# Deeper buffers for weight, K, V and context tiles, with the transposed W_r held in two stages and prepared twice

### What does this kernel compute?

```
ffn(x):  xr = mu_r*x + (1-mu_r)*x_prev          # x_prev: x shifted by one row
         xk = mu_k*x + (1-mu_k)*x_prev
         r  = sigmoid(xr @ W_r)
         return r * (relu(xk @ W_k)**2 @ W_v)
attn(x): q, k, v = x @ w_q.T, x @ w_k.T, x @ w_v.T
         return softmax(causal(q @ k.T / 32)) @ v @ w_o.T     # one head of width 1024
x = x + 0.5*ffn(layernorm(x))
x = x + attn(layernorm(x))
x = x + 0.5*ffn(layernorm(x))
```

### What was edited?

The transposed weight `wrT` was held in SBUF through the whole kernel; now the first stage and the last each have their own (`wrT`, `wrT3`), and the last stage loads and transposes `f_wr` again ahead of its other work. The buffers `wl` go from 2 to 4, `Kb` from 2 to 3, `Vb` from 3 to 4 (four V tiles are then loaded ahead instead of three), and `ctxt` and `ctxf` of the stage with w_o from 2 to 3.

```diff
-    wrT = nc.alloc_sbuf_tensor("wrT", [128, 8 * 1024], BF16)
-    wl = [nc.alloc_sbuf_tensor(f"wl_{k}", [128, 1024], BF16) for k in range(2)]
+    wl = [nc.alloc_sbuf_tensor(f"wl_{k}", [128, 1024], BF16) for k in range(4)]
...
         for oc in range(8):
-            wli = wl[oc % 2]
-            g.dma("gpsimd", wli[:], w3[oc], writes=(f"WL{oc % 2}",),
-                  slot=g.slot(f"WL{oc % 2}"))
+            wli = wl[oc % 4]
+            g.dma("gpsimd", wli[:], w3[oc], writes=(f"WL{oc % 4}",),
+                  slot=g.slot(f"WL{oc % 4}"))
...
     st = contextlib.ExitStack()
+    wrT = st.enter_context(nc.sbuf_tensor("wrT", [128, 8 * 1024], BF16))
     wkT = st.enter_context(nc.sbuf_tensor("wkT", [128, 8 * 1024], BF16))
...
     Kb = [st.enter_context(nc.sbuf_tensor(f"Kb_{k}", [128, 8 * 512], BF16))
-          for k in range(2)]
+          for k in range(3)]
     Vb = [st.enter_context(nc.sbuf_tensor(f"Vb_{k}", [128, 4 * 512], BF16))
-          for k in range(3)]
+          for k in range(4)]
...
         for kbi in range(b + 1):
-            kkey = f"KB_{kbi % 2}"
-            g.dma("sync", Kb[kbi % 2].ap().rearrange("p (c s) -> p c s", s=512),
+            kkey = f"KB_{kbi % 3}"
+            g.dma("sync", Kb[kbi % 3].ap().rearrange("p (c s) -> p c s", s=512),
...
     def p2_prefV(b):
-        for kbi in range(min(3, b + 1)):
-            vkey = f"VB_{kbi % 3}"
+        for kbi in range(min(4, b + 1)):
+            vkey = f"VB_{kbi % 4}"
...
         for kbi in range(b + 1):
-            vkey = f"VB_{kbi % 3}"
-            if fh == 1 or kbi >= min(3, b + 1):
+            vkey = f"VB_{kbi % 4}"
+            if fh == 1 or kbi >= min(4, b + 1):
...
     ctxt = [st.enter_context(nc.sbuf_tensor(f"ctxt_{k}", [128, G1 * 1024], BF16))
-            for k in range(2)]
+            for k in range(3)]
     ctxf = [st.enter_context(nc.sbuf_tensor(f"ctxf_{k}", [128, 8 * S1], BF16))
-            for k in range(2)]
+            for k in range(3)]
...
     st = contextlib.ExitStack()
+    wrT3 = st.enter_context(nc.sbuf_tensor("wrT3", [128, 8 * 1024], BF16))
     wkT3 = st.enter_context(nc.sbuf_tensor("wkT3", [128, 8 * 1024], BF16))
...
-               wrT, "WRT", wkT3, "WKT3", wvT3, "WVT3", cnt3, mid=mid)
+               wrT3, "WRT3", wkT3, "WKT3", wvT3, "WVT3", cnt3, mid=mid)
...
+    prep_weight("f_wr", wrT3, "WRT3")
     p3b_load(0)
     if NT1 > 1:
         p3b_load(1)
     p3b_stats(0)
     p3b_nrm(0)
     p3b_fm(0)
     prep_weight("f_wk", wkT3, "WKT3")
```

More of the change, by code:

```diff
@@ L225, in trf @@
                 return last
-            g.node("tensor", trf, reads=(f"WL{oc % 2}", "IDB"),
+            g.node("tensor", trf, reads=(f"WL{oc % 4}", "IDB"),
                    writes=(f"PT{ptk}",))
@@ L681, in sf @@
                             qh[:, 512 * ic + 128 * s:512 * ic + 128 * s + 128],
-                            Kb[kbi % 2][:, 512 * ic:512 * ic + N],
+                            Kb[kbi % 3][:, 512 * ic:512 * ic + N],
                             start=(ic == 0), stop=(ic == 7))
@@ L745, in p2_prefV @@
     def p2_prefV(b):
-        for kbi in range(min(3, b + 1)):
-            vkey = f"VB_{kbi % 3}"
+        for kbi in range(min(4, b + 1)):
+            vkey = f"VB_{kbi % 4}"
             g.dma("gpsimd",
-                  Vb[kbi % 3].ap().rearrange("p (gr d) -> p gr d", d=512),
+                  Vb[kbi % 4].ap().rearrange("p (gr d) -> p gr d", d=512),
                   sv_t[kbi][:, :, 0:512], reads=("RG_V",), writes=(vkey,),
@@ L802, in avf @@
                 last = None
-                vb3 = Vb[kbi % 3].ap().rearrange("p (gr d) -> p gr d", d=512)
+                vb3 = Vb[kbi % 4].ap().rearrange("p (gr d) -> p gr d", d=512)
                 for s in range(4):
@@ L854, in p3a_A @@
     def p3a_A(i):
-        ck_ = f"CTXT_{i % 2}"
-        c3 = ctxt[i % 2].ap().rearrange("p (gr d) -> p gr d", d=1024)
+        ck_ = f"CTXT_{i % 3}"
+        c3 = ctxt[i % 3].ap().rearrange("p (gr d) -> p gr d", d=1024)
         g.dma("sync", c3, sctx_t1[i], reads=("RG_ctx",), writes=(ck_,),
               slot=g.slot(ck_))
-        ctxf3 = ctxf[i % 2].ap().rearrange("p (c s) -> p c s", s=S1)
-        tm_to_fm(c3, ck_, ctxf3, f"CTXF{i % 2}", G1, lambda gq: 128 * gq, cnt4)
+        ctxf3 = ctxf[i % 3].ap().rearrange("p (c s) -> p c s", s=S1)
+        tm_to_fm(c3, ck_, ctxf3, f"CTXF{i % 3}", G1, lambda gq: 128 * gq, cnt4)
     def p3a_B(i):
@@ L866, in p3a_B @@
               slot=g.slot(xk_))
-        cf = ctxf[i % 2]
-        cfk = f"CTXF{i % 2}"
+        cf = ctxf[i % 3]
+        cfk = f"CTXF{i % 3}"
         for gq in range(G1):
```

### What does the profiler show before the change?

The page is one execution under the profiler, slowest core; times in us unless marked ns, Lnnn a source line. Parts: engine busy times, 40 slices in busy tenths (PEclk is TensorE's granted clock), DMA queues, the critical chain, the costliest instruction groups (busy, mean ns, idle before and its releaser), DMA issues.

```text
span 2450.5 us, 28759 instructions; the slowest of 8 cores (2427.7 to 2450.5 us)
## 1 busy us (share of the span) xinstructions
PE 1824.2 (74%) x9295; PEld 881.6 (36%) x9458; DVE 934.8 (38%) x1308; ACT 659.1 (27%) x946; POOL 347.5 (14%) x367
## 2 busy tenths in 40 slices
PE   2578888863698999767778788867489447888886
PEld 1333333322344444333334343423244233333332
DVE  2366777613112100054435233410022336677661
ACT  2332222213333333311231222232022033322221
POOL 1123322211000000000000101011100012232221
PEclk9999999985799999888999999989799759999998
DMA  7411110127323111165435443232578541111001
GB/s 177 66 69 70 69 70 35 50 84 176 86 103 122 68 70 69 69 193 176 138 112 172 129 131 128 95 105 84 152 257 296 206 69 69 69 69 69 35 37 67
DMA packets 109456, 264.11 MB, mean 108 GB/s; under 512 B 4720, under 2 KB 49920, under 8 KB 109312
## 3 DMA queue, kind: packets, MB, share of 16 engines
q0 software_dynamic: 42112, 140.52, 19.4%
q1 hardware_dynamic: 67200, 121.75, 15.0%
HBM read 197.24 MB, written 83.89 MB: 115 GB/s over the span
## 4 chain that ended last, share of the span: by engine, by line
PE 67%; DMA 14%; ACT 7%; issue 5%; DVE 4%; POOL 1%; ACTq 0%; POOLq 0%; DVEq 0%; SPq 0%; PEldq 0%
PE mm L310 19%; PE big L807 10%; PE big L327 7%; PE big L377 7%; PE mm L679 7%; DMA Kb<-S_K 4%; PE big L573 3%; PE big L876 3%; ACT pTs L795 3%; PE mm L342 2%; PE mm L396 2%; PE pt L223 2%; DMA wl<-f_wk 2%; ACT xnf L283 2%; DMA wl<-f_wr 1%
## 5 line engine op out<-in xcount | busy, mean ns | idle before, releaser
L807 PE MATMUL big<-Vb,pTs 128*128 128x512 bf16 x1027 | 252.5, 400 | 116.7 <-ACT pTs L795 63.3
L679 PE MATMUL mm<-Kb,qblk 128*128 128x512 bf16 (+3 forms) x1130 | 246.8, 378 | 60.1 <-DMA Kb<-S_K 51.8
L223 PE MATMUL pt<-idb_sb,wl 128*128 128x128 bf16 x576 | 72.8, 306 | 211.6 <-DMA wl<-a_wq 43.5
L377 PE MATMUL big<-wvT,relu 128*128 128x512 bf16 x768 | 170.9, 379 | 35.9 <-POOL relu L366 35.9
L807 PEld LDWEIGHTS big<-Vb,pTs 128*128 128x128 bf16 x1056 | 102.5, 101 | 254.8 <-issue 157.3
L679 PEld LDWEIGHTS mm<-Kb,qblk 128*128 128x128 bf16 x1152 | 113.8, 102 | 192.5 <-issue 84.5
L366 POOL TENSOR_TENSOR relu<-relu 128x512 bf16<-128x512 bf16 x128 | 160.7, 1257 | 86.9 <-ACT relu L363 85.9
L816 DVE TENSOR_SCALAR ctxsb<-big,liv 128x512 bf16<-128x512 f32 x64 | 48.1, 751 | 299.8 <-PE big L807 294.6
L692 DVE TENSOR_SCALAR srow<-mm 128x512 f32<-128x512 f32 (+3 forms) x114 | 74.9, 657 | 169.8 <-PE mm L679 169.7
L223 PEld LDWEIGHTS pt<-idb_sb,wl 128*128 128x128 bf16 x576 | 55.7, 137 | 229.0 <-issue 229.0
L310 PE MATMUL mm<-xn2f,wqT 128*128 128x512 bf16 x496 | 125.9, 418 | 15.5 <-ACT xn2f L283 14.8
(11 more groups left out here) (125 smaller groups left out, 2345.3 us busy)
## 6 DMA issues: line engine op xcount, KB each, us to landing
Kb<-S_K SPq DMA_DIRECT2D x36, 1024.0 KB, 6.4
Vb<-S_V POOLq DMA_DIRECT2D x72, 512.0 KB, 4.2
x<-x SPq DMA_DIRECT2D x8, 2048.0 KB, 12.6
S_x<-x POOLq DMA_DIRECT2D x8, 2048.0 KB, 8.0
x1t<-S_x SPq DMA_DIRECT2D x8, 2048.0 KB, 11.2
x1c<-S_x SPq DMA_DIRECT2D x8, 2048.0 KB, 8.9
S_x<-x1c POOLq DMA_DIRECT2D x8, 2048.0 KB, 9.3
x2c<-S_x SPq DMA_DIRECT2D x8, 2048.0 KB, 9.1
```

The source lines that it names most:

```text
L223: last = e.transpose(pt[ptk][:, 128 * ic:128 * ic + 128], wli[:, 128 * ic:128 * ic + 128], idb[:])
L377: last = e.matmul(big[sl][:, 512 * h:512 * h + 512], relu_b[:, S * ic + 128 * m:S * ic + 128 * m + 128], wvT[:, 1024 * ic + 512 * h:1024 * ...
L679: last = e.matmul(mm[k][:, 0:N], qh[:, 512 * ic + 128 * s:512 * ic + 128 * s + 128], Kb[kbi % 2][:, 512 * ic:512 * ic + N], start=(ic == 0 ...
L807: last = e.matmul(acc_ap(s), pTs4[s][kbi][:, 128 * j:128 * j + 128], vb3[:, j, :], start=(kbi == 0 and j == 0), stop=(kbi == b and j == jmax))
```

### How long did it take before?

| what | value |
|---|---|
| time, median of 3 runs | 2451.74 us (2449.38 to 2454.0) |
| the profiled execution's own time | 2452.0 us |
| its span on the slowest core | 2450.5 us |
| TensorE matmul busy | 1824.2 us (74%) |
| VectorE, ScalarE, GpSimd busy | 934.8, 659.1, 347.5 us |
| chain that ended last: PE, DMA, ACT | 67%, 14%, 7% |
| one load of a K tile, 1024 KB | 6.4 us from issue to landing |
| one load of half a V tile, 512 KB | 4.2 us |

### What was predicted before the run?

TensorE was taken to set the pace nearly throughout, so the gain is its waits for loads, less work put ahead of the last stage: 2452 - 27 - 4 - 30 - 8 - 12 + 20 = 2391 us, between 2365 and 2430.

### Faster or slower?

Run time went down by 3.1%.

The changed kernel took 2374.16 us (median of 9 runs) against 2451.83 us: a ratio of 0.9687, 95% interval 0.9676 to 0.9697, some 77 us faster. The forecast was 2391 us, in a range of 2365 to 2430.

The account below looks back on a forecast made before the run.

Parts of the forecast that it names:

- The weight loads free of other traffic: f_wk and f_wv, first and last stage: four loads in flight cut 3.06 us a tile to 2.1, 15 us each, 30 together.
- The weights between: a_wq, a_wk, a_wv and a_wo: DMA already at 0.87 to 0.91, so four buffers give little, 12 us over the four.
- The first stage: First feed-forward stage: 15 us saved on f_wk and f_wv, and 8 us where the DMA is already busy.
- The second preparation of f_wr: Last stage: preparing f_wr ahead of its first transposes loses 20 us with four weight buffers, 30 us with two.
- The attention: Attention stage: third K buffer saves 27 us of TensorE's K waits, fourth V buffer 4 us; the 16.9 us K wait stays.
- The 4 us for V: Attention stage: with V buffers modulo 4 one of two other V waits goes, 4 us; the last block's 11.0 us stays.
- The context buffer: Stage with w_o: the third context buffer gives nothing.
- The other side: Slower case: weight loads not sped, 30 us paid in last stage, K waits only move; about 2465 us, chance of slower 0.06.

### Why was the prediction right, and which terms were mis-sized?

**The main cause.** The kernel is 77 us faster mainly because four weight tiles are in flight instead of two. Four weight buffers alone, on the kernel before, gave a ratio of 0.973, 66 us; the full change with the weight buffers put back to two took as long as before (1.0003). The third K buffer is worth another 35 us in the attention (703.0 us without it, 667.6 with it), and more than half of that is paid back: the second preparation of f_wr costs 20.6 us in the last stage, and the third context buffer between 1 and 5 in the w_o stage.

**The weight loads free of other traffic: right.** The forecast took 15 us for f_wk and f_wv in the last stage, from 3.06 us a tile to 2.1. With the buffers alone that stage fell by 16.2 us (517.2 to 501.0). The reason shows in the time from issue to landing of these loads, first before (1959 to 2008 us) and then after (1903 to 1936 us):

```profile
DMA to landing us min/median/max: 3.4/4.3/5.2
```

```profile
DMA to landing us min/median/max: 4.2/5.3/7.0
```

One load takes longer with four in flight, 5.3 us against 4.3, but twice as many are on the way. From the first tile's transposes to the last's it is 15 steps in 42.9 us before (1964.01 to 2006.95) and in 26.0 us after (1908.30 to 1934.25): 2.86 and 1.73 us a step. The Trainium skill, "DMA: Bandwidth & Descriptors", section "Rules for kernel authors", advises for overlapping loads with compute to issue a load early and to wait for it late, so that its fixed setup cost overlaps. The trace agrees in that a longer landing time went with a shorter step; how much of a landing time is a fixed cost no run here shows.

**The weights between, the largest miss.** The forecast gave 12 us to a_wq, a_wk, a_wv and a_wo together, because four buffers give little where the DMA is already busy at 0.91. The q/K/V stage alone gained 19.9 us and the w_o stage 6.5 (185.2 to 178.7, buffers alone). The forecast's reason held for a_wq, whose last transposes ended 40.2 us after the stage's first load before and 39.3 after (slowest cores). It was wrong to stretch it over a_wk and a_wv, where the DMA had room: its share was 0.71 before and 0.99 after (columns: length, PE, PEld, DVE, ACT, POOL, granted clock, DMA share, GB/s).

```profile
593.00:642.00 49.00, 15.66 (x126) 11.90 (x124) 14.67 (x35) 16.72 (x19) 7.40 (x14) 0.50 0.71 148
```

```profile
566.00:599.00 33.00, 13.59 (x122) 10.39 (x121) 14.18 (x34) 16.17 (x18) 6.34 (x12) 0.58 0.99 204
```

Transposes of these two weights before, from the timeline:

```profile
593.47 2.17 PE L223 MATMUL pt<-idb_sb,wl 128*128 128x128 bf16 x16 [0.25 <-ACT xn2f L283]
599.96 1.01 PE L223 MATMUL pt<-idb_sb,wl 128*128 128x128 bf16 x8 [4.32 <-DMA wl<-a_wk]
...
641.74 1.01 PE L223 MATMUL pt<-idb_sb,wl 128*128 128x128 bf16 x8 [1.60 <-DMA wl<-a_wv]
```

and after:

```profile
565.87 0.61 PE L222 MATMUL pt<-idb_sb,wl 128*128 128x128 bf16 x8 [0.65 <-ACT xn2f L282]
567.03 0.61 PE L222 MATMUL pt<-idb_sb,wl 128*128 128x128 bf16 x8 [0.55 <-ACT xn2f L282]
567.94 0.61 PE L222 MATMUL pt<-idb_sb,wl 128*128 128x128 bf16 x8 [0.31 <-ACT wkTa L228]
569.10 0.61 PE L222 MATMUL pt<-idb_sb,wl 128*128 128x128 bf16 x8 [0.55 <-ACT wkTa L228]
573.67 1.01 PE L222 MATMUL pt<-idb_sb,wl 128*128 128x128 bf16 x8 [3.97 <-DMA wl<-a_wk]
...
598.84 1.01 PE L222 MATMUL pt<-idb_sb,wl 128*128 128x128 bf16 x8 [1.78 <-DMA wl<-a_wv]
```

Four tiles instead of two lie ready when TensorE is done with the first block of x, and the sixteen tiles take 33 us (565.9 to 598.8) instead of 48 (593.5 to 641.7). Of the 17 us between the forecast of 2391 and the measured 2374, some 9 lie in these two stages of the changed kernel (19.9 and 1.4 us gained, 12 forecast) and 3 in the first stage.

**The first stage: 26 us instead of 23.** There 8 us were expected up to the first transposes of activations, which came 13.1 us earlier. The DMA share up to there rose from 0.87 to 0.94, and the first block of x was later: its statistics began at 22.4 us instead of 18.4. So with more loads in flight the weights seem to have taken time from the loads of x. These were not what TensorE waited for: in both kernels its first transposes of activations follow the last transposes of f_wr after the same 4.74 us.

**The second preparation of f_wr: right.** Expected were 20 us with four buffers and 30 with two; measured were 20.6 (521.6 against 501.0) and 26.2 (543.4 against 517.2).

**The attention: the sum right by luck, its parts not.** Expected were 27 us from K waits and 4 from V, 31 in all, and the stage fell by 31.0 (698.6 to 667.6). That the sum came out is luck: two terms were too large, and a third, which made up for them, was not in the forecast. The K waits fell by less, from 45.0 to 23.4 us (medians over the cores). The matmuls of the scores gave the rest: they were busy 247.2 us before and 236.3 after, and 248.7 with the K buffers alone put back to two (medians). On the slowest core of each, before, after and with two K buffers (count, busy us, mean ns, idle before):

```profile
L679 PE MATMUL mm<-Kb,qblk 128*128 128x512 bf16 (+3 forms) x1130 | 246.8, 378 | 60.1 <-DMA Kb<-S_K 51.8
```

```profile
L679 PE MATMUL mm<-Kb,qblk 128*128 128x512 bf16 (+3 forms) x1130 | 236.9, 368 | 40.1 <-DMA Kb<-S_K 31.7
```

```profile
L679 PE MATMUL mm<-Kb,qblk 128*128 128x512 bf16 (+3 forms) x1152 | 250.8, 381 | 63.6 <-DMA Kb<-S_K 56.8 <-DVE srow L692 6.8
```

Busy times by stretch before, around two of the K waits (columns as above):

```profile
1212.00:1222.00 10.00, 6.45 (x30) 2.74 (x28) 6.59 (x10) 0.00 (x0) 0.00 (x0) 1.00 0.98 296
1222.00:1232.00 10.00, 9.34 (x35) 3.99 (x37) 4.66 (x7) 0.00 (x0) 0.00 (x0) 0.83 0.25 81
1394.00:1405.00 11.00, 6.29 (x29) 2.65 (x28) 6.43 (x10) 0.00 (x0) 0.00 (x0) 0.93 1.00 291
1405.00:1420.00 15.00, 14.34 (x55) 6.07 (x57) 7.51 (x11) 0.60 (x1) 0.00 (x0) 0.82 0.33 107
```

and after, at the start of a block, where there is no such wait:

```profile
1234.00:1250.00 16.00, 15.22 (x71) 6.77 (x71) 13.18 (x20) 0.00 (x0) 3.72 (x5) 1.00 0.63 175
1250.00:1272.00 22.00, 21.39 (x109) 10.38 (x110) 14.94 (x24) 2.67 (x5) 0.00 (x0) 1.00 0.80 256
```

TensorE had waited 4.1 and 5.3 us for K there, and the granted clock of the stretch behind was 0.83 and 0.82, between the two levels of 1.2 and 2.4 GHz, so TensorE went part of it at the lower one; in the block shown without the wait it stays at 1.00. Not every K wait was followed by such a stretch (behind one of 3.5 us, at 1303 us, the clock stayed at 1.00), but taken together they cost more than their own length, and the forecast had counted only the length. The Trainium skill, "TensorE: Matmul & The Clock Gate", section "HAM oscillation — how this bites in real kernels", describes a kernel in which TensorE waits for each tile's load between short bursts of matmuls and starts the next burst at the lower clock. This trace agrees for the two waits shown, which stood in otherwise busy stretches.

The 4 us for V were not there. With three V buffers instead of four the V waits were 5 us longer (28.9 against 23.9), yet the stage took the same time (667.8 us against 667.6): where the V wait goes, TensorE waits for VectorE to read the accumulators, 22.1 us in six waits instead of 18.4 in five.

**The context buffer: expected to do nothing, and it costs.** SyncE's loads at the start of the w_o stage, before:

```profile
1746.89 0.91 SPq L85 DMA_DIRECT2D ctxt<-S_ctx  x2
1747.85 0.50 SPq L85 DMA_DIRECT2D x1c<-S_x  x1
1784.04 0.36 SPq L85 DMA_DIRECT2D ctxt<-S_ctx  x1
```

and after:

```profile
1670.76 1.00 SPq L85 DMA_DIRECT2D ctxt<-S_ctx  x2
1671.81 0.50 SPq L85 DMA_DIRECT2D x1c<-S_x  x1
1672.35 1.43 SPq L85 DMA_DIRECT2D ctxt<-S_ctx  x1
1673.82 8.85 SPq L85 DMA_DIRECT2D x1c<-S_x  x1
```

The third buffer lets a context tile and a second block of the residual, 3 MB, be asked for some 35 us earlier in the stage, while w_o's tiles are still to come, which TensorE waits for. With two weight buffers that made the stage 6.6 us longer (191.8 against 185.2). The tiles of w_o landed later, here from issue to landing on the slowest core, first in the kernel before and then in the changed kernel with two weight buffers:

```profile
DMA to landing us min/median/max: 3.6/5.9/9.1
```

```profile
DMA to landing us min/median/max: 3.4/7.8/10.9
```

The last transposes of w_o then began 39.1 us after the stage's first load instead of 32.5 (medians over the cores), which is the whole 6.6. Four weight buffers hide part of it: runs with three context buffers took 181.5 to 183.8 us, with two 178.7 and 180.4, and w_o was ready 29.1 to 31.1 us after the first load against 26.5 and 27.8. That it is the early loads, and not something else that the third buffer changes, is argued from these landing times; no run held these loads back by themselves.

**The other side.** The case for a slower time had two parts: that deeper queues don't speed the loads, and that the K waits only move. Neither held: the step between weight tiles fell to 1.73 us, and in the attention the waits for V and for VectorE changed by -2.1 and +3.7 us (medians), against 21.6 us of K waits that went.

### What carries over to other kernels?

A stage that loads tile after tile with a landing time of 4.3 us, a step of 2.9 us and DMA engines little more than half busy asks for more tiles in flight, not for faster loads; price it for every stage that has the loop, and look at each part of a stage for itself. Price a wait of TensorE by its length and by the clock of the matmuls behind it. A buffer that lets a load start earlier is no gain in itself: ask what the earlier load will compete with, and whether another wait stands behind the one that it removes.

### What was not expected of the hardware?

More loads in flight made a single load slower and the stage faster: K tiles landed after 9.3 us instead of 6.4 (medians of the page), off the path, and the attention was 31 us shorter. And two waits of 4.1 and 5.3 us for a K tile were followed by stretches at a granted clock of 0.83 and 0.82; with most of the K waits gone the scores' matmuls were busy 11 us less on a core (median, 247.2 to 236.3).
